# Weighted sums over nodes moved from matmuls with a broadcast operand to VectorE, with new places in the order of work

## The edit

For each pair VectorE now multiplies the inputs by sj (two products of 128 x 1024) and reduces the result over the eight blocks (one reduction of 128 x 2048 to 128 x 256) into `row`, which is free at that time. TensorE then sums over the partitions alone, with one narrow matmul per batch against a column of ones (`h_ext[:, 0, 0, D:D + 1]`). In the first pair the new matmuls and their ring unit come after the transposes of the first two blocks of adj. In the other pairs they come after the first row's matmuls, and that row waits group by group for the values instead of for the whole. GpSimd sets the ones first. ScalarE copies `u_sb` after half of the layer norm of the pair before.

```diff
+        def weighted(p):
+            return (r2[:, 2 * N:4 * N], r5[:], r4[:, 0:2 * N], r3[:, 0:2 * N])[p].rearrange("p (s n d) -> p s n d", s=S, n=NB)
...
             def weighted_inputs(p):
                 b = bank("u", p)
-                pe.wait_ge(freed["d"], order[place["v", p, S - 1, 2]])
-                for s in range(S):
-                    for jb in range(NB):
-                        last = nc.tensor.matmul(ring[:, b, s * P:(s + 1) * P], pair_of(p)[:, jb, s, :],
-                                                s_j[:, jb, s, :].to_broadcast([P, P]),
-                                                start=(jb == 0), stop=(jb == NB - 1))
+                pe.wait_ge(z_ready, p + 1)
+                for s in range(S):
+                    last = nc.tensor.matmul(ring[:, b, s:s + 1], row[:, s, :], h_ext[:, 0, 0, D:D + 1], start=True, stop=True)
                 ready(last, "u", p)
...
             def relation_hop(p, ib):
...
                 for jb in range(NB):
+                    if ib == 0 and jb % 3 == 0:
+                        pe.wait_ge(freed["d"], order[place["v", p, S - 1, jb // 3]])
...
-            weighted_inputs(0)
             pe.wait_ge(wt_done, 1)
...
             transposes_adj(0)
             transposes_adj(1)
+            weighted_inputs(0)
             relation_hop(0, 0)
             sums(0)
...
                 values(p)
+                relation_hop(p, 0)
                 weighted_inputs(p)
-                relation_hop(p, 0)
                 sums(p)
...
             for ib in range(NB):
                 at_high(ib)
+                if ib == 1:
+                    copy_small(u_sb[:], S, "u", 0)
...
                 value_high(p)
-                copy_weighted(p)
                 norm0(p - 1, 1)
+                copy_small(u_sb[:], S, "u", p)
...
+            def weigh(p):
+                for s in range(S):
+                    last = nc.vector.tensor_tensor(weighted(p)[:, s, :, :], pair_of(p)[:, :, s, :],
+                                                   s_j[:, :, s, :].to_broadcast([P, NB, D]), ALU.mult)
+                link(last)
+                nc.vector.tensor_reduce(row[:], weighted(p).rearrange("p s n d -> p s d n"), mybir.AxisListType.X,
+                                        ALU.add).then_inc(z_ready, 1)
...
             value_low(0)
+            dve.wait_ge(freed["d"], order[place["v", 0, S - 1, 2]])
+            weigh(0)
             mask_plain(0)
             at_low(0)
...
                 value_low(p)
+                dve.wait_ge(freed["d"], order[place["v", p, S - 1, 2]])
+                weigh(p)
```

More of the change, by code:

```diff
@@ L232, in gnn_kernel @@
         unit("a", "wt")
-        unit("a", "u", 0)
         unit("a", "wsd")
@@ L236, in gnn_kernel @@
         unit_at(1)
+        unit("a", "u", 0)
         unit("d", "sum", 0)
@@ L321, in gnn_kernel @@
         v_hi_done = sem("v_hi_done")
+        z_ready = sem("z_ready")
         mv0_ready = sem("mv0_ready")
@@ L820, in copy_small @@
                 nc.scalar.activation(to, ring[:, u % RING, 0:n], ACT.Copy).then_inc(freed["a"], 1)
[L822 to L826, removed]
             def at_high(ib):
@@ L975, in _ @@
             act.sem_inc(wt_done, 1)
-            copy_weighted(0)
             copy_small(w1[:, D:D + 2], 2, "wsd")
@@ L1452, in roots2 @@
                 roots(mv2[:, sl, :, :], rs2[:, sl, :], nm2[:, sl, :], S, nm2_ready)
+            pool.memset(h_ext[:, :, :, D:D + 1], 1.0)
             pool.memset(ident[:], 0.0).then_inc(zeroed, 1)
@@ L1459, in _ @@
             pool.memset(half_t[:], -0.5)
-            pool.memset(h_ext[:, :, :, D:D + 1], 1.0)
             link(pool.memset(minus_t[:], -1.0))
```

## The program it belongs to

```python
sj = inputs @ w_j                                   # b, n
si = inputs @ w_i                                   # b, n
res = si[:, :, None] + sj[:, None, :] + relation[None] * w_r + g_b
agg = jnp.einsum('bij,bjd->bid', res, inputs)
return agg @ weight + bias
...
x = _layernorm(x + _L0_gnn_ref(x, adj, ...), axis=-1)
x = _layernorm(x + _L1_gnn_ref(x, adj, ...), axis=-1)   # attention over adj > 0
x = _layernorm(x + _L2_gnn_ref(x, adj, adj, ...), axis=-1)
x = _layernorm(x + _L3_gnn_ref(x, adj, adj, ...), axis=-1)
```

## Baseline

| quantity | value |
|---|---|
| median of three runs | 1012.14 us |
| profiled execution, its own time | 1018.9 us |
| its span in the profile | 1017.1 us |
| TensorE busy | 885.3 us (87%) |
| VectorE busy | 535.3 us (53%) |
| ScalarE busy | 291.1 us (29%) |
| share of the chain that ended last: PE, DVE, DMA, ScalarE's queue | 63%, 14%, 12%, 3% |

### One profiled run, no edit

The page is one execution under the profiler, slowest core; times in us unless marked ns, Lnnn a source line. Parts: engine busy times, 40 slices in busy tenths (PEclk is TensorE's granted clock), DMA queues, the critical chain, the costliest instruction groups (busy, mean ns, idle before and its releaser), DMA issues.

```text
span 1017.1 us, 14611 instructions
## 1 busy us (share of the span) xinstructions
PE 885.3 (87%) x6003; PEld 821.5 (81%) x6003; DVE 535.3 (53%) x1348; ACT 291.1 (29%) x579; POOL 101.6 (10%) x138
## 2 busy tenths in 40 slices
PE   5999984975599984388999999999998999999996
PEld 5999884864488873378999999999997888888885
DVE  1654483461758984178777877775141311304555
ACT  3241514113333221244443535433212222210000
POOL 0010011011000110000320120021001000001221
PEclk9999997897799997599999999999999999999999
DMA  9115977876595689912201100000093000075022
GB/s 296 49 40 102 148 58 103 63 20 45 150 71 158 181 137 31 195 33 63 63 1 63 43 22 1 2 1 1 1 251 81 0 1 1 1 202 129 1 83 83
DMA packets 139426, 75.55 MB, mean 74 GB/s; under 512 B 28640, under 2 KB 134368, under 8 KB 139360
## 3 DMA queue, kind: packets, MB, share of 16 engines
q1 hardware_dynamic: 104384, 57.65, 29.4%
q10 hardware_dynamic: 34976, 16.98, 10.4%
HBM read 50.40 MB, written 24.22 MB: 73 GB/s over the span
## 4 chain that ended last, share of the span: by engine, by line
PE 63%; DVE 14%; DMA 12%; ACT 5%; ACTq 3%; issue 2%; SPq 0%; POOLq 0%; DVEq 0%; POOL 0%
PE ring L652 13%; PE ring L676 9%; PE ring L702 9%; PE ring L562 7%; PE att L602 7%; DMA square_kept<-r 7%; DVE r_plain L1163 4%; DVE r_plain L1166 4%; PE ring L622 3%; PE ring L688 3%; PE ring L690 3%; PE ring L616 3%; ACTq L839 2%; DMA h_kept<-r_plain 2%; DMA dst_row<-e_sd 2%
## 5 line engine op out<-in xcount | busy, mean ns | idle before, releaser
L652 PE MATMUL ring<-r,at_hi 128*128 128x256 f32 x1024 | 191.8, 288 | 0.0
L652 PEld LDWEIGHTS ring<-r,at_hi 128*128 128x128 f32 x1024 | 158.9, 191 | 0.0
L602 PE MATMUL att<-h_ext,r_plain 128*128 128x129 f32 x1024 | 130.0, 285 | 25.2 <-ACT r_plain L874 25.0
L602 PEld LDWEIGHTS att<-h_ext,r_plain 128*128 128x128 f32 x1024 | 124.4, 200 | 29.7 <-ACT r_plain L874 23.4
L652 PE MATMUL ring<-r,at_lo 128*128 128x256 f32 x512 | 144.8, 283 | 0.0
L874 ACT ACTIVATE r_plain<-r_plain,e_d 128x1024 f32<-128x1024 f32 x64 | 73.2, 1150 | 113.6 <-DVE r_plain L1166 112.8
L562 PE MATMUL ring<-r,at_hi 128*128 128x256 f32 x512 | 98.5, 292 | 4.4 <-issue 2.4
L616 PE MATMUL ring<-at_hi,r 128*128 128x512 f32 x256 | 83.6, 402 | 19.6 <-DVE r L1198 19.6
L652 PEld LDWEIGHTS ring<-r,at_lo 128*128 128x128 f32 x512 | 97.8, 191 | 0.0
L1163 DVE SCALAR_TENSOR_TENSOR r_plain<-r_plain,e_d 128x1024 f32<-128x1024 f32 x64 | 81.6, 1274 | 22.3 <-DMA r_plain<-shift_row 22.1
L676 PE MATMUL ring<-at_hi,r 128*128 128x512 f32 x256 | 82.3, 398 | 4.0 <-issue 4.0
(11 more groups left out here) (118 smaller groups left out, 1316.0 us busy)
## 6 DMA issues: line engine op xcount, KB each, us to landing
r_plain<-in_adj_dram SPq DMA_DIRECT2D x16, 512.0 KB, 7.2
r_plain<-shift_row SPq DMA_DIRECT2D x16, 512.0 KB, 5.1
square_kept<-r ACTq DMA_DIRECT2D x32, 256.0 KB, 5.0
xq<-in_x_dram SPq DMA_DIRECT2D x8, 512.0 KB, 7.0
transposed_kept<-at_hi ACTq DMA_DIRECT2D x8, 512.0 KB, 8.8
transposed_kept<-at_lo ACTq DMA_DIRECT2D x8, 512.0 KB, 10.9
r_plain<-dst_row SPq DMA_DIRECT2D x8, 512.0 KB, 5.0
at_lo_plain<-in_adj_dram SPq DMA_DIRECT2D x8, 512.0 KB, 10.4
```

What stands on the lines that cost most here:

```text
L602: last = nc.tensor.matmul(att[:, k0, k * (D + 1):(k + 1) * (D + 1)], pt(g)[:, (b0 + k) * P:(b0 + k + 1) * P], h_ext[:, b % S, jb, :], star ...
L652: nc.tensor.matmul(ring[:, b, 0:S * D], a[:, jb, ib * P:(ib + 1) * P], z(hop, lo)[:, jb, :], start=(jb == 0 and n == 0), stop=False)
```

## Measured

Slower: a run takes 0.55% more time than it did.

Over 20 runs each the changed kernel took 1018.22 us and the kernel before 1012.68 us (medians). The ratio is 1.0055, with a 95% interval of 1.0030 to 1.0081: about 5.6 us slower. One run of each kernel, of 2248.49 and 3035.47 us, stands apart and is left out of the ratio.

What follows compares the result with a forecast made beforehand. TensorE was taken to bound the kernel where the change acts. Pairs two to four give 5 us, less the first pair's loss and possible loss at the store; likeliest gain 3 us: 1012 - 3 = 1009 us, between 1000 and 1019 us.

Steps and rivals of the forecast that it cites:

- VectorE's work costs about 5 us: Per pair on VectorE: each 128 x 1024 product costs 1.27 us, the 2048-element reduction about twice that, about 5 us in all.
- in the first pair the gap takes VectorE's work, up to 1 us lost: First pair: VectorE's 4.64 us idle before adj's low part takes the work; first row starts unchanged or up to 1 us later.
- in a later pair the sums start 5.7 us after the last value is split, instead of 6.7: Row overlaps VectorE's 5 us, then narrow matmul and ScalarE's copy, about 0.7 us; pairs two and three gain 1 us.
- the idle time and the clock: TensorE idles about 3 us per pair, its clock falls, rows slow, the store's stall grows: some 8 us net cost, 1020 us.
- what is won ahead of the long issue of a store may be lost there: Third pair, ScalarE's queue stands 17.70 us on one store's issue; if transfers set that end, earlier gains are lost.
- the fourth pair gives some 3 us: Fourth pair, where the old matmuls ran slowly (6.28 us): moving the sums to VectorE gives back some 3 us.

## Afterwards

### Why the prediction was wrong

The forecast was 1009 us, 3 us faster. The kernel became 5.6 us slower: the medians are 1018.22 and 1012.68 us, the ratio 1.0055 (1.0030 to 1.0081). The number lies just inside the range of 1000 to 1019 us, and the direction is wrong. Pair one was to lose up to 1 us and lost 2.71; pairs two and three were to win 1 us each and lost 1.62 and 2.89; the fourth was to win 3 us and won 4.35.

**The main cause.** Forming the weighted sums on VectorE puts 2.36 us of products and 3.59 us of reduction, 5.95 us, in the path of every pair, in place of 3.81 us of matmuls (6.28 us in the fourth), and leaves TensorE idle, so that its granted clock falls. In the same new order, the kernel with TensorE's matmuls has a ratio of 0.9954 to the kernel before, the one with VectorE's sums 1.0055. VectorE's part therefore costs 10.2 us, and the new order by itself gains 4.7. With the reduction replaced by a copy of one block, so that the sum over blocks is left out, the ratio was 0.9939: the reduction is worth 11.8 us, which is more than the whole loss. That figure holds both the reduction's own time and the slower matmuls behind the gap that it makes; no run separates the two in the time of the whole kernel.

**Step: VectorE's work costs about 5 us.** This is the step that failed. The products were sized well (1.22 us each against 1.27). The reduction of 2048 elements was put at twice a 1024-element operation, 2.5 us, and measured 3.59. It reads eight values 512 bytes apart for each output. With those values side by side it took 2.29 us, and three additions of halves did the same sum in 2.41 us and brought the kernel to a ratio of 1.0000 (0.9967 to 1.0033). The Trainium skill, "SBUF — State Buffer", section "Door 1: The DMA port swizzle", says that SBUF works in lines of 16 bytes and that an access that goes to a new line pays a penalty. The two durations here, 3.59 against 2.29 us, go the same way. The Trainium skill gives, in "VectorE: DVE Perf Modes", section "The perf-mode tier table", 2293 ns for a `tensor_tensor` in fp32 on 2048 elements, and puts `tensor_reduce` in the same tier, 1x. The trace agrees for the reduction read in a row (2286 ns).

**Step: in the first pair the gap takes VectorE's work, up to 1 us lost.** Also missed. The 4.64 us in which VectorE idled ahead of adj's low part existed because the transposes stood behind the 3.81 us of matmuls. The change moves the transposes forward to 20.31 us, and the matmuls kept on TensorE could then use the time: with the new order and the old matmuls the first row started at 24.79 us and its 24 matmuls took 2.87 us at a granted clock of 1.00. That was the gain to be had, 4.4 us in this pair alone, and VectorE's sums spent it. With them the row started at 30.33 us instead of 28.87, and its 24 matmuls took 5.46 us instead of 4.59 in the chain: TensorE had worked 0.99 us in the 8.0 us ahead of it, and the granted clock was 0.51 over the row, against 0.63 before. From the last copy of sj to the values of pair two the first pair took 46.98 us against 44.27 before and 44.24 with the old first pair put back.

**Step: in a later pair the sums start 5.7 us after the last value is split, instead of 6.7.** Missed as well, and with it the 1 us that pairs two and three were to give back. The sums started 79.78 - 72.68 = 7.10 us after it in pair two, against 77.02 - 70.35 = 6.67 us before. The reduction took 1.1 us more than assumed, and the narrow matmuls with ScalarE's copy took 1.1 us instead of 0.7. The overlap with the first row worked as forecast, but the row is shorter than the work that it hides behind, so TensorE idled 4.05 us. The stores behind ScalarE's copy started 6.79 us after the last value was split, against 4.03 before: 2.8 us later, where 1.5 had been assumed.

**Step: the idle time and the clock.** The forecast named this as the strongest way to the other side, gave it 8 us with a growth of the store's stall, and put it at nothing in the sum. It should have stood in the sum: it is real, though smaller, and the stall did not grow (17.94 us against 17.70). In the second pair the granted clock was 0.62 over the 4.5 us behind the gap, a mean of its two levels, 1.2 and 2.4 GHz (0.5 and 1.0), against 1.00 before. With the gap filled by matmuls it was 1.00 again, and pairs two and three together were 1.18 + 2.66 = 3.8 us shorter. With 0.9 us in the first row, the rows show 4.7 us against the kernel before. The kernel's ratio stayed at 1.0057, since the filler takes time of its own in the fourth pair. So the clock's share is shown in the rows of the traces and not in the time of the whole kernel.

**Step: what is won ahead of the long issue of a store may be lost there.** Wrong. The 17.7 us issue starts when ScalarE reaches it and lasts 16.66 to 17.97 us in seven of the eight kernels; in the eighth, where the first pair alone was put back to TensorE, the chain shows 13.19 us of it, behind a longer issue of the store ahead. It ended near 160.3 us before, 167.5 in the changed kernel and 153.6 with the new order and the old matmuls. Gains and losses ahead of it pass through it.

**Step: the fourth pair gives some 3 us.** Borne out in size, in part by luck: from its values to the first scores the changed kernel took 86.12 us against 90.47. The sums, which start 15.06 us after the values instead of 17.03, give 1.97 us of the 4.35. In the kernel before, TensorE also waits 2.38 us in this pair's rows for nothing that the profile names, and the changed kernel has no such wait; the forecast had no term for that. The fourth pair brought the lag of 6.83 us down to 2.48 in the two profiled executions.

What stays open: between that 2.48 us and the 5.6 us of the medians there are 3 us that no trace places, though the interval of the ratio reaches down to 3.0 us. The rest of the program varied by 10 us from trace to trace, and the waits for the stores of the squared adj in the chain varied from 58.2 to 82.7 us; what sets them was not tried.

### What to carry to other kernels

Before work moves from one engine to another, count what the receiving engine does next for the same consumer: VectorE had idle time here, but the low parts of adj stood behind it in its queue, so 5.95 us of new work delayed the row although the engine was only 53% busy. Count also what the engine that gives the work away does in the meantime: TensorE idled, and its next matmuls ran at a lower clock. Try the reordering and the move of work separately, since here one gained 4.7 us and the other cost 10.2. Price a reduction by how it steps through memory, from a row with the same step, and where the axis has a power of two entries far apart compare it with additions of halves.

### What the runs showed of the hardware

- An fp32 reduction of 2048 elements on VectorE took 3.59 us with the summed values 512 bytes apart and 2.29 us with them side by side. A product of 1024 elements took 1.22 us writing in a row and 2.07 us writing with a step of 32 bytes. The step costs in writing as in reading.
- TensorE's granted clock was 0.62 over the 4.5 us that followed 4.05 us of idle time, and 1.00 where matmuls filled it. Four small fp32 matmuls (eight instructions) took 1.81 us in the first case and 1.13 us in the second. A row of 24 matmuls took 2.87 us at 1.00, 4.59 us at 0.63 and 5.46 us at 0.51.
- Three kernels do the 16 full matmuls in the fourth pair, and each shows 2.3 to 3.2 us in that pair's rows in which TensorE waited for nothing that the profile names; the five that leave them out show at most 1.0 us. The cause wasn't tried.
